# Attention of a local transformer layer: q's norm moved into the exponential, k's norm moved to VectorE, low halves of weights moved behind other work

## The chip, the cores and the metric

The kernel runs on the 8 cores of one Trainium2 chip. Each of the four batches goes to two cores, which repeat its work and differ in the half of the output's columns that they finish. The metric is the time of the slowest core in microseconds.

## The reference

Three blocks follow each other on `x` (128 rows of 512 for each batch): a cross attention over a context of 2048 rows, a causal attention with 8 heads, and a local transformer of 6 layers. The change is in the transformer alone, so only that is shown, in short:

```python
for i in range(6):
    x = attn_layer(shift_tokens(x), ...) + x
    x = ffn_layer(shift_tokens(x), ...) + x

def attn_layer(x, Wqkv, qs, ksc, Wo):          # 16 heads of 64
    q, k, v = split(x @ Wqkv)
    q = q / max(norm(q), 1e-12) * qs
    k = k / max(norm(k), 1e-12) * ksc
    q = q * cos * scale + rotate_half(q) * sin * scale
    k = k * cos / scale + rotate_half(k) * sin / scale
    return softmax(8 * q @ k.T + causal mask) @ v @ Wo

def ffn_layer(x, g, b, W1, b1, W2, b2):
    a, gate = split(layernorm(x) * g + b @ W1 + b1)
    return (a * gelu(gate)) @ W2 + b2
```

All is in float32, and the products are formed to float32's accuracy. The norm of q's row is one number for each row and head; so is the norm of k's row.

## The kernel before, in words

All engines run programs written out by hand, with a semaphore for each kind of step; an engine takes its steps in the order of its list, and a step that waits holds up all that stand behind it on that engine.

**Weights.** A layer reads 17 chunks of its weights (`CHUNKS`: six for q, k and v, numbers 0 to 5; two for the attention's output, 6 and 7; three pairs of gate and value, 8 to 13; three for the second matrix, 14 to 16). They pass through a ring of 12 slots; SyncE asks for a chunk when the chunk that held its slot has been used (L1236 to L1262). For the products with x on the left, chunks are parted into a high half in a reduced format, which ScalarE writes (`split_hi`, L1188), and a low half, the rest, which VectorE writes (`split_lo`, L1193, one of four pieces of 128 rows at a time). TensorE then forms three products for each piece (L1718, L1719, L1726). `SPLIT_HI` and `SPLIT_LO` say which pieces are written at which place of the engines' lists; numbers from 17 on are the next layer's chunks.

**Attention.** TensorE's list (`ATTENTION_PE`) is: products k0, q0, k1, q1 (k and q of the heads 0 to 7, called half 0, and of 8 to 15, called half 1), `turn 0` (the transposes of q's and k's rows of half 0, L1798), product v0, `scores 0` (L1807, L1813), product v1, `turn 1`, the transposes of the probabilities (`turn_probs`, L1821), `scores 1`, the products with the values (L1834) and the output's two chunks `out 0` and `out 1` (L1705). For each of k0, q0, k1, q1, numbered r = 0 to 3: ScalarE copies the rows (`straight`, L1324) and squares them (L1326); VectorE multiplies them by the cosines (L1492), GpSimd by the sines (`sines`, L1437); VectorE sums the squares (L1502), halves them (L1508), and takes one Newton step (L1523, L1527, L1531) on the inverse norm that ScalarE found with a logarithm and an exponential (L1331, L1335); VectorE adds the two parts of the rotation (L1517, L1518). Then the rows are multiplied by the inverse norm: k's rows by GpSimd (`keys`, L1447), q's rows by VectorE (`scale`, L1211). `turn` waits for both. The transposed q goes to SBUF by VectorE (`queries`, L1484), the transposed k by ScalarE (`keys`, L1344, L1345).

**Softmax.** The scores of half a come in two groups of four heads. VectorE takes the largest of each row and head (`max`, L1537) and its negative (`negate`, L1542); ScalarE forms four exponentials with that as bias and sums them on the way (`exp`, L1355); VectorE inverts the sums (L1547) and multiplies (`divide`, L1552).

**Behind the attention.** `out 1` forms columns 256 to 511 first; VectorE adds them to X (L1573) when they are done, TensorE shifts those rows by one (L1841), VectorE takes the moments (L1575 to L1582), ScalarE the inverse deviation (L1375, L1377), VectorE norms (L1588 to L1602). TensorE fills this time with 12 products that nothing reads (`keep_clock`, L1687, `WARM`), and then turns the normed rows (L1866). GpSimd makes the next layer's tables (L1427) behind its second `keys`. In the second half of a layer, TensorE forms gate 0, value 0, gate 1, then turns the hidden rows of 0 (L1885), which VectorE forms (L1620), and so on.

## Time and profile before

| | |
|---|---|
| time, median of 3 runs (lowest to highest) | 673.33 us (667.3 to 677.09) |
| profiled execution: its time | 671.82 us |
| profiled execution: span of the slowest core (core 0) | 669.7 us |
| spans of all cores | 655.3 to 669.7 us |
| mean granted TensorE clock of core 0 | 0.957 |
| the two attentions ahead of the transformer | 188 us |
| the six layers in order | 80.4, 83.6, 76.6, 81.8, 78.8, 80.5 us |
| busy on core 0: TensorE, VectorE, ScalarE, GpSimd | 586.3, 464.7, 368.8, 82.3 us |

The span runs from a core's first to its last instruction; the profiled execution's time is 2.1 us more than the span. The layers' borders are the starts of the first transposes of X (L1743). "Granted clock" is the share of full speed that TensorE had in a stretch, 1.00 being 2.4 GHz and 0.50 being 1.2 GHz, with values between for a stretch that holds some of each.

### The profile page before, as it was taken

To read this page: it belongs to the slowest core of one execution; us is meant where nothing else is said; L and a number is where in the kernel's file an instruction comes from. 1 tells how busy PE (TensorE), PEld (TensorE's weight loads), DVE (VectorE), ACT (ScalarE), POOL (GpSimd) and SP (SyncE) were. 2 spreads that over 40 slices of the span, in tenths; PEclk is the share of its full clock that TensorE was granted. 3 is DMA by queue.
4 is the path that set the end of the run, shared out by engine and by line. 5 is a ranking of instruction groups with operands and counts; after the bars stand their busy time and mean duration, and the time that the engine had idled before them with its cause. 6 is when DMAs were issued, how large, how long until landed. Compare 5 with 4: busy or idle time off the path is not lost.

```text
span 669.7 us, 9541 instructions; the slowest of 8 cores (655.3 to 669.7 us)
## 1 busy us (share of the span) xinstructions
PE 586.3 (88%) x3389; PEld 451.7 (67%) x3389; DVE 464.7 (69%) x930; ACT 368.8 (55%) x818; POOL 82.3 (12%) x79
## 2 busy tenths in 40 slices
PE   8999888998888789788898789977899878997878
PEld 4787655766666559666596558865588655876657
DVE  3756775865649775587858976679666887758760
ACT  3423685874447646466465836467364674556611
POOL 0100000005443000230004100031000400022000
PEclk8999898999989899978999989989899898998899
DMA  7416999957839347993499946896379944996000
GB/s 212 120 33 134 220 227 237 272 190 249 242 72 301 134 131 174 307 297 117 153 238 314 283 131 200 209 294 212 126 210 279 304 131 136 211 327 208 1 0 8
DMA packets 71835, 128.00 MB, mean 191 GB/s; under 512 B 7527, under 2 KB 20905, under 8 KB 70350
## 3 DMA queue, kind: packets, MB, share of 16 engines
q1 hardware_dynamic: 71790, 127.41, 67.0%
q8 instruction: 27, 0.44, 0.3%
q14 instruction: 18, 0.15, 0.1%
HBM read 113.89 MB, written 0.13 MB: 170 GB/s over the span
## 4 chain that ended last, share of the span: by engine, by line
PE 35%; DVE 21%; DMA 11%; issue 4%; ACT 1%; DVEq 0%; ACTq 0%
PE proj L1718 6%; PE proj L1719 6%; PE proj L1726 6%; DMA ring_raw<-in_L_ffn_W_dram 5%; PE proj L1705 3%; PE score L1705 3%; DVE ring_raw_as L1193 3%; DMA more<-in_L_ffn_W_dram 3%; DMA late<-in_L_ffn_W_dram 3%; DVE prob L1552 2%; DVE rowmax L1537 2%; DVE qkv_rows L1211 2%; DVE late_lo L1193 2%; PE proj L1687 2%; PE score L1813 2%
## 5 line engine op out<-in xcount | busy, mean ns | idle before, releaser
L1718 PE MATMUL proj<-ring_hi,xt 128*128 128x512 f32 (+1 forms) x288 | 115.2, 401 | 1.4 <-ACT xt L1308 0.5
L1193 DVE TENSOR_TENSOR ring_raw_as<-ring_raw,ring_hi 128x512 fp32r<-128x512 f32 (+1 forms) x152 | 88.9, 647 | 0.0
L1726 PE MATMUL proj<-ring_hi,xt 128*128 128x512 f32 (+1 forms) x288 | 76.1, 383 | 0.0
L1437 POOL TENSOR_TENSOR turned_half<-straight,cur_tab 128x512 f32<-128x512 f32 x24 | 37.4, 1569 | 312.4 <-ACT straight L1324 312.4
L1188 ACT CAST ring_hi<-ring_raw 128x1024 fp32r<-128x1024 f32 (+1 forms) x76 | 72.2, 991 | 6.0 <-DMA ring_raw<-in_L_ffn_W_dram 5.9
L1719 PE MATMUL proj<-ring_raw_as,xt 128*128 128x512 f32 (+1 forms) x176 | 68.2, 388 | 0.0
L1718 PEld LDWEIGHTS proj<-ring_hi,xt 128*128 128x128 f32 x288 | 56.0, 194 | 16.5 <-issue 4.0
L1726 PEld LDWEIGHTS proj<-ring_hi,xt 128*128 128x128 f32 x288 | 53.3, 191 | 9.3
L614 DVE TENSOR_REDUCE chunkmax<-score_a 128x1 f32<-128x512 f32 x64 | 43.4, 687 | 16.8 <-PE score_a L788 16.7
L1193 DVE TENSOR_TENSOR late_lo<-late,ring_hi 128x512 fp32r<-128x512 f32 (+1 forms) x88 | 53.0, 660 | 0.0
L494 ACT ACTIVATE prob_a<-score_a,rowmax_a 128x512 f32<-128x512 f32 x64 | 43.7, 692 | 12.2 <-DVE rowmax_a L618 12.2
L1188 ACT CAST ring_hi<-late 128x1024 fp32r<-128x1024 f32 (+1 forms) x44 | 43.1, 1013 | 2.0 <-DMA late<-in_L_ffn_W_dram 1.9
L1620 DVE TENSOR_TENSOR prob<-proj,straight 128x512 f32<-128x512 f32 (+1 forms) x18 | 11.4, 633 | 45.4 <-ACT straight L1387 17.1
L822 PE MATMUL turn_a<-ident,prob_a 128*128 128x128 f32 x256 | 41.7, 287 | 0.8 <-DVE probT_a L637 0.4
L1719 PEld LDWEIGHTS proj<-ring_raw_as,xt 128*128 128x128 f32 x176 | 34.2, 194 | 5.7
L1394 ACT COPY hidT<-turnb 128x512 f32<-128x512 f32 (+1 forms) x18 | 9.3, 516 | 51.1 <-PE turnb L1885 51.1
L822 PEld LDWEIGHTS turn_a<-ident,prob_a 128*128 128x128 f32 x256 | 30.3, 145 | 10.5 <-issue 6.9
L1355 ACT ACTIVATE prob<-score,negmax 128x128 f32<-128x128 f32 x96 | 34.2, 376 | 4.3 <-DVE negmax L1542 3.8
L301 POOL TENSOR_TENSOR ring_raw_as<-ring_raw,ring_hi 128x1024 fp32r<-128x1024 f32 x7 | 18.2, 2608 | 140.2 <-ACT ring_hi L471 140.2
L1719 PE MATMUL proj<-late_lo,xt 128*128 128x512 f32 (+1 forms) x88 | 34.4, 391 | 0.0
L1798 PE MATMUL turnb<-ident,qkv_rows 128*128 128x128 f32 x96 | 15.3, 312 | 19.4 <-DVE qkv_rows L1211 19.4
L1308 ACT CAST xt<-turnb 128x256 fp32r<-128x256 f32 x24 | 8.6, 373 | 39.3 <-PE turnb L1866 14.6
(251 smaller groups left out, 1266.0 us busy)
## 6 DMA issues: line engine op xcount, KB each, us to landing
ring_raw<-in_L_ffn_Wqkv_dram SPq DMA_DIRECT2D x24, 1024.0 KB, 7.6
ring_raw<-in_L_ffn_W_dram SPq DMA_DIRECT2D x18, 1024.0 KB, 17.6
late<-in_L_ffn_W_dram SPq DMA_DIRECT2D x12, 1024.0 KB, 15.8
late<-in_L_ffn_Wqkv_dram SPq DMA_DIRECT2D x10, 1024.0 KB, 7.7
ring_raw<-in_L_ffn_Wo_dram SPq DMA_DIRECT2D x6, 1024.0 KB, 12.1
ring_raw<-in_L_ffn_W_dram SPq DMA_DIRECT2D x8, 684.0 KB, 15.0
late<-in_L_ffn_Wo_dram SPq DMA_DIRECT2D x5, 1024.0 KB, 16.8
ring_raw_as<-ring_hi SPq DMA_DIRECT2D x16, 256.0 KB, 8.3
```

The lines of the kernel that those rows point to most:

```text
L301: ops.tensor_tensor(slot_lo[c][:, cols], slot_raw[c][:, cols], slot_hi[c][:, cols].bitcast(F32), ALU.subtract).then_inc(done, 1)
L494: nc.scalar.activation(prob[:, h % 2, 512 * c:512 * c + 512], score_bank(h, c), ACT.Exp, bias=rowmax[:, h % 2:h % 2 + 1], accum_out=sums[: ...
L614: nc.vector.tensor_reduce(chunkmax[:, h % 2, c:c + 1], score_bank(h, c), AX.X, ALU.max).then_inc(chunkmax_ready, 1)
L822: ins = nc.tensor.transpose(turnb[:, c % 2, t * P:(t + 1) * P], prob[:, h % 2, at:at + P], ident[:])
L1188: nc.scalar.copy(hi[high_slot(g)][:, ts, 0:n], raw[g % RING][:, ts, 0:n]).then_inc(hi_ready.sem, 1)
L1193: nc.vector.tensor_tensor(piece(lo, g, t), piece(raw, g, t), piece(hi, g, t).bitcast(F32), ALU.subtract).then_inc(lo_ready.sem, 1)
L1355: ins = nc.scalar.activation(prob[:, a, h], score[:, h], ACT.Exp, bias=negmax[:, a, h:h + 1], accum_out=psums[:, a, h:h + 1])
L1437: nc.gpsimd.tensor_tensor(turned_half[:, r % 2].rearrange("p (h d) -> p h d", h=HALF), straight[:, r % 2].rearrange("p (h d) -> p h d", h= ...
L1705: ins = nc.tensor.matmul(dst, rows(t)[r], raw[g % RING][r, t, cols], start=first and t == 0, stop=last and t == count - 1)
L1718: nc.tensor.matmul(dst, high(t)[r], hi[high_slot(g)][r, t, cols], start=first and t == 0, stop=False)
L1719: nc.tensor.matmul(dst, high(t)[r], lo[g % RING][r, t, cols], start=False, stop=False)
L1726: ins = nc.tensor.matmul(dst, low(t)[r], hi[high_slot(g)][r, t, cols], start=False, stop=last and t == count - 1)
```

## The change

- q's rows are no longer multiplied by their inverse norm. The scores of a row and head come out too large by q's norm. The exponential takes the inverse norm as a factor, read from SBUF (`scale=rnorm[...]`), and `negate` multiplies the largest score by it as well, which makes it an operation with two inputs that also waits for that norm.
- k's rows are multiplied by their inverse norm on VectorE instead of GpSimd: `keys 0` stands in front of `newton3 1`, `keys 1` behind `negate 0 0`. `turn` waits for q's rotation and k's scaled rows.
- The place `max1` of the low halves, between the copy of the first turned probabilities and the last two `invert` and `divide`, is gone. `div1` holds 1 piece (2 before), `p1` 7 (3), `wo` 3 (8), `ln` 11 (6).
- ScalarE copies v1 in front of k's second half instead of between two exponentials, and writes the high half `v1` behind the two `mix` copies.
- The 12 products that keep the clock are 9, in parts of 4, 3 and 2: the second part waits for the moments, the third for the inverse deviation.

```diff
-WARM = 12
+WARM_LN = (4, 3, 2)
...
-SPLIT_LO = {"x": [(5, 0), (5, 1), (5, 2), (5, 3)], "max0": [(8, 0), (8, 1)], "max1": [(8, 2), (8, 3), (9, 0)],
-    "div1": [(9, 1), (9, 2)], "p1": [(9, 3), (10, 0), (10, 1)], "wo": [(10, 2), (10, 3), (11, 0), (11, 1), (11, 2), (11, 3),
-    (12, 0), (12, 1)], "ln": [(12, 2), (12, 3), (13, 0), (13, 1), (13, 2), (13, 3)], "g0": [(17, 0), (17, 1)],
+SPLIT_LO = {"x": [(5, 0), (5, 1), (5, 2), (5, 3)], "max0": [(8, 0), (8, 1)], "div1": [(8, 2)],
+    "p1": [(8, 3), (9, 0), (9, 1), (9, 2), (9, 3), (10, 0), (10, 1)], "wo": [(10, 2), (10, 3), (11, 0)],
+    "ln": [(11, 1), (11, 2), (11, 3), (12, 0), (12, 1), (12, 2), (12, 3), (13, 0), (13, 1), (13, 2), (13, 3)],
+    "g0": [(17, 0), (17, 1)],
...
 ATTENTION_ACT = (...
-    ("keys", 1), ("exp", 0, 1), ("probs", 0), ("exp", 1, 0), ("values", 1),
-    ("exp", 1, 1), ("split", "v1"), ("mix", 0, 0), ("mix", 0, 1), ("probs", 1), ...)
+    ("values", 1), ("keys", 1), ("exp", 0, 1), ("probs", 0), ("exp", 1, 0),
+    ("exp", 1, 1), ("mix", 0, 0), ("mix", 0, 1), ("split", "v1"), ("probs", 1), ...)
 ATTENTION_DVE = (...
-    ("newton2", 1), ("newton3", 1), ("scale", 0), ("sums", 2), ("halve", 2), ("queries", 0), ("straight", 2),
+    ("newton2", 1), ("keys", 0), ("newton3", 1), ("sums", 2), ("halve", 2), ("queries", 0), ("straight", 2),
...
-    ("max", 0, 0), ("newton1", 3), ("newton3", 2), ("newton2", 3), ("negate", 0, 0), ("newton3", 3), ("rotate", 3),
-    ("scale", 1), ("max", 0, 1), ...
+    ("max", 0, 0), ("newton1", 3), ("newton3", 2), ("newton2", 3), ("negate", 0, 0), ("keys", 1), ("newton3", 3), ("rotate", 3),
+    ("max", 0, 1), ...
-    ("max", 1, 1), ("negate", 1, 1), ("probs", 0), ("split", "max1"), ("invert", 1, 0), ("divide", 1, 0),
+    ("max", 1, 1), ("negate", 1, 1), ("probs", 0), ("invert", 1, 0), ("divide", 1, 0),
...
-ATTENTION_POOL = (("sines", 0), ("sines", 1), ("keys", 0), ("sines", 2), ("sines", 3), ("keys", 1))
+ATTENTION_POOL = (("sines", 0), ("sines", 1), ("sines", 2), ("sines", 3))
...
                     ins = nc.scalar.activation(prob[:, a, h], score[:, h], ACT.Exp, bias=negmax[:, a, h:h + 1],
+                                               scale=rnorm[:, 2 * a + 1, h:h + 1],
...
                 dve.wait_ge(max_ready.sem, max_ready.at(l, n))
-                nc.vector.tensor_scalar(negmax[:, a, hs], rowmax[:, hs], -1.0, None, ALU.mult).then_inc(negmax_ready.sem, 1)
+                dve.wait_ge(newton_done.sem, newton_done.at(l, 2 * a + 2))
+                nc.vector.scalar_tensor_tensor(out=negmax[:, a, hs], in0=rowmax[:, hs], scalar=-1.0, in1=rnorm[:, 2 * a + 1, hs],
+                                               op0=ALU.mult, op1=ALU.mult).then_inc(negmax_ready.sem, 1)
...
             def turn_heads(a):
-                pe.wait_ge(q_scaled[a].sem, q_scaled[a].at(l, 1))
+                pe.wait_ge(rotated.sem, rotated.at(l, 2 * a + 2))
                 pe.wait_ge(k_scaled.sem, k_scaled.at(l, a + 1))
...
-            keep_clock(out_of("h0"), WARM)
+            keep_clock(out_of("h0"), WARM_LN[0])
+            pe.wait_ge(stats_ready.sem, stats_ready.at(l, 2))
+            keep_clock(out_of("h0"), WARM_LN[1])
+            pe.wait_ge(rstd_ready.sem, rstd_ready.at(l, 1))
+            keep_clock(out_of("h0"), WARM_LN[2])
```

## Rows read from the trace of the kernel before

**Rows 1.** The page's first part: busy time, share, instructions.
```profile
PE 586.3 (88%) x3389; PEld 451.7 (67%) x3389; DVE 464.7 (69%) x930; ACT 368.8 (55%) x818; POOL 82.3 (12%) x79
```

**Rows 2.** TensorE in time order: start, duration, engine, line, operation, count, idle ahead, releaser.
```profile
203.92 1.09 PE L1798 MATMUL turnb<-ident,qkv_rows 128*128 128x128 f32 x8 [1.67 <-DVE qkv_rows L1211]
...
287.37 1.97 PE L1798 MATMUL turnb<-ident,qkv_rows 128*128 128x128 f32 x8 [6.06 <-DVE qkv_rows L1211]
...
366.71 1.09 PE L1798 MATMUL turnb<-ident,qkv_rows 128*128 128x128 f32 x8 [1.81 <-DVE qkv_rows L1211]
...
525.65 1.09 PE L1798 MATMUL turnb<-ident,qkv_rows 128*128 128x128 f32 x8 [2.46 <-DVE qkv_rows L1211]
```

**Rows 3.** VectorE in time order, ahead of layer 2's first turn.
```profile
363.65 0.17 DVE L1527 TENSOR_TENSOR step_tmp<-step_tmp,ss 128x8 f32<-128x8 f32 x1
363.86 1.05 DVE L1531 SCALAR_TENSOR_TENSOR rnorm<-step_tmp,rnorm 128x8 f32<-128x8 f32 x1
365.01 1.64 DVE L1211 TENSOR_TENSOR qkv_rows<-qkv_rows,rnorm 128x512 f32<-128x512 f32 x1
```

**Rows 4.** GpSimd in time order, the same stretch.
```profile
363.84 1.04 POOL L1447 TENSOR_TENSOR qkv_rows<-qkv_rows,rnorm 128x512 f32<-128x512 f32 x1 [1.73 <-DVE rnorm L1531]
364.84 1.26 POOL L1437 TENSOR_TENSOR turned_half<-straight,cur_tab 128x512 f32<-128x512 f32 x1
```

**Rows 5.** ScalarE in time order, the same stretch: its copy of r = 2.
```profile
363.63 0.57 ACT L1324 COPY straight<-proj 128x512 f32<-128x512 f32 x1
```

**Rows 6.** Groups by line: shapes and count, busy us and mean ns, idle ahead.
```profile
L494 ACT ACTIVATE prob_a<-score_a,rowmax_a 128x512 f32<-128x512 f32 x64 | 43.7, 692 | 12.2 <-DVE rowmax_a L618 12.2
L1355 ACT ACTIVATE prob<-score,negmax 128x128 f32<-128x128 f32 x96 | 34.2, 376 | 4.3 <-DVE negmax L1542 3.8
L1387 ACT ACTIVATE straight<-proj 128x512 f32<-128x512 f32 x12 | 7.2, 600 | 2.9 <-PE proj L1726 2.8
```

**Rows 7.** VectorE in time order, layer 1, from the probabilities to the layer norm.
```profile
304.53 1.89 DVE L1193 TENSOR_TENSOR ring_raw_as<-ring_raw,ring_hi 128x512 fp32r<-128x512 f32 x3
...
315.03 0.42 DVE L1564 COPY mixT<-turnb 128x256 f32<-128x256 f32 x1 [3.38 <-PE turnb L1834]
315.37 4.54 DVE L1193 TENSOR_TENSOR ring_raw_as<-ring_raw,ring_hi 128x512 fp32r<-128x512 f32 x8
```

**Rows 8.** TensorE in time order, the same part of layer 1, then of layer 2.
```profile
307.38 0.63 PE L1821 MATMUL proj<-ident,prob 128*128 128x128 f32 x4 [1.96 <-DVE prob L1552]
308.19 0.80 PE L1821 MATMUL proj<-ident,prob 128*128 128x128 f32 x4 [0.19 <-DVE prob L1552]
...
320.30 0.70 PE L1841 MATMUL score<-X,shiftm 128*128 128x256 f32 x2 [1.93 <-DVE X L1573]
...
324.67 0.41 PE L1866 MATMUL turnb<-ident,turned_half 128*128 128x128 f32 x2 [0.65 <-DVE turned_half L1602]
...
396.05 0.70 PE L1841 MATMUL score<-X,shiftm 128*128 128x256 f32 x2 [1.93 <-DVE X L1573]
...
397.02 4.44 PE L1687 MATMUL proj<-mask,ident 128*128 128x512 bf16 x12
401.30 0.60 PE L1866 MATMUL turnb<-ident,turned_half 128*128 128x128 f32 x4
```

**Rows 9.** Stretches: length, then busy time by engine, granted clock, DMA share, GB/s.
```profile
307.00:314.00 7.00, 6.43 (x26) 5.12 (x28) 4.62 (x9) 2.69 (x4) 0.00 (x0) 0.76 0.03 5
...
396.00:401.30 5.30, 5.25 (x17) 2.43 (x18) 3.60 (x11) 0.50 (x2) 0.00 (x0) 0.68 0.56 176
...
525.60:530.90 5.30, 5.25 (x20) 4.15 (x20) 4.40 (x11) 3.12 (x7) 1.12 (x1) 0.68 0.99 273
```

**Rows 10.** Layer 2's first hidden rows on VectorE, and TensorE's turn of them.
```profile
408.30 0.69 DVE L1620 TENSOR_TENSOR prob<-proj,straight 128x512 f32<-128x512 f32 x1 [1.68 <-issue]
...
411.05 0.60 PE L1885 MATMUL turnb<-ident,prob 128*128 128x128 f32 x4
```

**Rows 11.** ScalarE's longest wait for a weight's transfer, layer 1.
```profile
278.96 1.05 ACT L1188 CAST ring_hi<-ring_raw 128x1024 fp32r<-128x1024 f32 x1 [4.62 <-DMA ring_raw<-in_L_ffn_W_dram]
```

32 lines of the change are left out of this document (12 added, 20 removed).

## The prediction

> **What bounds the kernel now.** I read the page's busy shares first [rows 1]: TensorE works 88% of the span and VectorE 69%, so the time is TensorE's own work plus the gaps in it, and the change takes nothing from TensorE but 3 short products a layer. So I went to TensorE in time order and asked in each layer which gaps it has and what ends them. Four places return in all six layers. (a) Ahead of `turn 0` it idles, 1.67 us in layer 0, 6.06 in layer 1, 1.81 in layer 2 and 2.46 in layer 4; layers 3 and 5 lie between layers 4 and 1. The releaser is each time VectorE's scaling of q's rows [rows 2]. (b) Ahead of the turned probabilities of half 1 it idles 1.96 us for the `divide` [rows 8]; on VectorE three low halves stand in front of it [rows 7]. (c) Inside `out 1` it idles 1.93 us for the addition to X [rows 8], which stands behind eight low halves [rows 7]. (d) Ahead of the layer norm's transposes it idles 0.65 us in layer 1, while in layer 2 its own 12 filling products run until they start [rows 8]. The chain of waits runs over these same steps. A gap has a second price: behind some of them the granted clock falls. Over the 5.3 us from `turn 0` of layer 4 it was 0.68, over `out 0` of layer 1 0.76, over the filling products of layer 2 0.68 [rows 9]; in full speed's terms these stretches lose 0.32 x 5.3 = 1.7, 0.24 x 7 = 1.7 and 1.7 us.
>
> **(a) The start of turn 0.** On VectorE `newton2 1` ends at 363.82 in layer 2; then `newton3 1` takes 1.05 us and the scaling of q 1.64 [rows 3]. Neither is its own work: GpSimd multiplies k's rows from 363.84 to 364.88 and starts its next `sines` at 364.84, for 1.26 us [rows 4], and the two VectorE operations end just behind the one, and half a microsecond behind the other. The two engines block each other where both read two inputs. The Trainium skill (SBUF — State Buffer, section "SBUF: two separate sides") says that of a VectorE operation with two SBUF inputs and a GpSimd one, whichever starts first holds the shared ports for its whole length and the other waits. The trace agrees; by the same rule `newton3 1` will wait for `sines 2`, which is in the sum below at nothing.
> After the change `keys 0` starts at about 363.85 and takes 0.69 us, the length of such a product undisturbed [rows 10], so it ends at 364.5. GpSimd can't disturb it: its `keys` is gone, and `sines 2` waits for ScalarE's copy, which ends at 363.63 + 0.57 = 364.20 [rows 5], 0.35 us after `keys 0` started. So `turn 0` may start 366.71 - 364.5 = 2.2 us earlier, but not before product q1 has ended, which is the whole idle time in layers 0 and 2. Sum: 1.67 + 1.81 + 4 x 2.2 = **12.3 us**. What is late next: `newton3 1` now stands behind `keys 0` and is blocked by `sines 2` until about 365.7; all behind it still comes 0.9 us earlier than now, since the scaling ended at 366.6. The 0.9 is less than 2.2, but product v0 stands between `turn 0` and `scores 0` and covers the difference.
> In half 1, `keys 1` for `scale 1` is the same work on the same engine, the GpSimd product that held `newton3 3` is gone, and turn 1 follows product v1 without a gap: nothing on the path. `negate` with two inputs: 0.15 to 1.05 us are the ends that its kind shows, free and blocked (the blocked one is in [rows 3]); only `negate 0 1` meets GpSimd's tables, and TensorE is at turn 1 then, so I take nothing and keep 0.9 x 6 = 5.4 us for the range.
>
> **(b) The place max1.** Three low halves, from 304.53 to the next operation at 306.34, are 1.8 us [rows 7], all of them on the way to the `divide` that TensorE waits for. Without them `invert 1 0` follows the copy of probabilities directly; its exponentials are long done. 6 x 1.8 = **10.8 us**. Against it stands the factor. An exponential with its bias read from SBUF took 692 ns at 512 columns, one function of the same size without such an operand 600 [rows 6]; so an operand read from SBUF costs 92 ns. The 96 exponentials [rows 6] get a second one. Bounds: nothing, if ScalarE's slack takes it all, and 96 x 0.092 = 8.8 us. ScalarE runs three groups of four and a copy nearly without a pause up to the last `invert`; each group grows by 0.37 us, the first two have some 0.5 us of slack between them, so I take 0.6 us a layer, **-3.6 us**. The Trainium skill (ScalarE: Activation LUTs, section "What ACT_TABLE_LOAD costs") gives about 93 ns for each such operand, which speaks against the change by the same amount; by that rule, the trace agrees.
>
> **(c) Behind it.** `p1` now holds 7 low halves, 7 x 0.6 = 4.2 us at the pace of [rows 7], and stands ahead of `mix 1 1`. From the start of the last turned probabilities (308.19) VectorE needs 0.65 for the transposes, 0.6 for the copy and 4.2, so the mix may be copied 5.45 us after it; at full clock TensorE would have it ready after about 5.15. That is 0.3 us late: **-1.8 us** for six layers. Layer 1 took 315.03 - 308.19 = 6.84 us at clock 0.76 [rows 7 to 9], so there it isn't in the way. Then `wo`: 3 low halves for 8. From the mix to the shift of rows are 320.30 - 315.03 = 5.27 us, 1.93 of them TensorE's idle time [rows 7, 8]. Copy, three low halves and the addition need 0.42 + 1.8 + 0.42 = 2.6 us, less than the 3.34 that TensorE works, so the whole idle time goes: 6 x 1.93 = **11.6 us**. The low halves don't vanish. Five more stand behind the layer norm, 3 full pieces and 2 narrower ones, about 2.7 us. They are covered: VectorE idles 1.68 us ahead of the first hidden rows, which end at 408.99, and TensorE wants them at 411.05 [rows 10]; 2.7 - 1.68 = 1.0 us late against 2.06 of slack. If that cover is short by x, each layer pays x.
>
> **(d) The filling products.** In layer 2 the shift is followed by the transposes 401.30 - 396.05 = 5.25 us later, in layer 1 324.67 - 320.30 = 4.37 [rows 8]. Layers 2, 3 and 4 are of the first kind. With 4, then 3 behind the moments and 2 behind the deviation, even at half clock (0.36 us each) the last ends with VectorE's norm. 3 x 0.88 = **2.6 us**.
>
> **Sum.** 12.3 + 10.8 - 3.6 - 1.8 + 11.6 + 2.6 = 31.9 us without any change of clock. The clock: it fell behind `turn 0` in layers 1, 3, 4 and 5, and over `out 0` in layers 0, 1, 3 and 5. The idle ahead of `turn 0` shrinks to 0.3 us in layer 4 and stays near 3.9 in layer 1; that ahead of the turned probabilities to about 0.2. If it all comes back but in layer 1's first place, it is 3 x 1.25 (ScalarE's copy of k is late by the rest of the 1.7) + 4 x 1.7 = 10.5 us. I count half, 5.2, since the attention keeps TensorE only three quarters busy and a fall may move elsewhere. 31.9 + 5.2 = 37. Against the profiled execution's own 671.8 us (1.5 below the median of 673.3) that is **635 us**.
>
> **Rivals.**
> 1. The clock comes back everywhere: 671.8 - 42.4 = 629; with ScalarE's factor covered as well, 626. For it: the gaps that go are those in front of the falls. Against: layer 2 has the same 1.96 gap, holds the clock over `out 0` and loses it at the filling products, so gap and fall aren't tied closely. Chance 0.18 for under 630.
> 2. The clock gets worse: nine filling products with pauses in place of twelve without, and the first product behind them starts at half speed. Six times 1.5 us, and nothing back elsewhere: 671.8 - 31.9 + 9 = 649. For it: the pauses add about 0.7 us idle. Against: the 1.93 us pause ahead of them is gone. Chance 0.13.
> 3. The transfers take it back. ScalarE waits up to 4.62 us for a chunk at `rot0`, with all behind it [rows 11]. If each of five layers loses 2.5 us more there: 635 + 12.5 = 648. Against: that chunk's request and its use both hang on the product phase, whose length doesn't change, and the transfer engines idle 0.97 of 7 us before it [rows 9]. Chance 0.07.
> 4. `sines 2` gets the ports first. It needs ScalarE's copy 0.35 us earlier than now; then `keys 0` waits up to 1.26 us [rows 4] in six layers: 635 + 7.6 = 643. Chance 0.05.
> 5. Little changes: the five moved low halves push the first hidden rows past TensorE's turn and further waits follow in the product phase. To leave less than 13.5 us of gain they would have to cost 4 us a layer, more than the 2.7 they last. Chance 0.05, and 0.03 for the change doing less than it says in other ways, at 660 to 673.
> 6. Slower: the factor makes the exponential itself slow. No row shows one with both bias and factor read from SBUF. To turn 37 us into a loss of 13.5 it would have to cost 50 us over 96 exponentials, 0.53 us each, from 376 ns to 900 [rows 6]; at 0.6 us it gives 692. Nothing but the missing row speaks for it. Chance 0.02.
>
> **Numbers.** My forecast's own case (630 to 642) has 0.47. The range takes in the whole return with ScalarE's cost covered and the bounds on the low side (622), and rivals 2 to 4 on the high side (651). Differences under 2% (13.5 us) are what a measurement of this kernel can't tell from none; faster than that (under 659.8) are all but rivals 5 and 6: 0.90; within it 0.08; slower 0.02.
>
> **What would show it.** Idle ahead of `turn 0` under 0.4 us in layers 0, 2 and 4, and VectorE's `keys 0` at 0.69 us: (a) right. The four exponentials of a group 0.37 us longer: the factor. Idle ahead of the turned probabilities near 0.3 with VectorE's `divide` ending 1.2 to 1.8 us sooner after `max 1 0`: (b). No idle between `out 1` and the shift, and the first hidden rows ahead of TensorE's turn: (c). From shift to transposes 4.4 us in all of layers 0 to 4: (d). Granted clock of core 0 above 0.957: the clock's part. Wrong it would be if `keys 0` showed more than 1.2 us, if new idle time stood ahead of `turn` of the hidden rows, or if ScalarE's wait at `rot0` grew.

## The result, and the profile after

The changed kernel takes 629.57 us (median of 4 runs, 626.29 to 632.21) against 675.21 for the kernel before beside it; the ratio is 0.939 with a 95% interval of 0.928 to 0.950. Some executions are longer, with the cores of one die at a lower granted clock; medians here take in all executions, ratios leave those out. The forecast was 635 us in a range of 622 to 651, with 0.90 on faster. The profiled execution took 632.21 us against the 671.8 from which the sum was made: 39.6 us less, where the sum said 37. That the total is near does not make its terms right: below, one step counted at nothing had a price, one term subtracted cost nothing, one was half of what it should be, one came out at its number for another reason, and the slowest core kept waits that another one lost.

The page's busy times and its chain of waits:

```profile
PE 570.1 (91%) x3371; PEld 443.1 (70%) x3371; DVE 456.0 (72%) x930; ACT 378.0 (60%) x818; POOL 66.1 (10%) x67
...
PE 49%; ACT 7%; DMA 6%; DVE 5%; issue 2%; DVEq 0%; ACTq 0%
```

These lines are core 7's, the slowest now; those of [rows 1] are core 0's, the slowest before. TensorE's busy time went from 586.3 to 570.1 between the two, and on core 0 itself to 561.0, with only 18 products fewer: the stages below show that most of this is products that no longer run at half clock. In the chain, VectorE's share was 21% before and is 5% now, TensorE's was 35% and is 49%. ScalarE's rose from 1% to 7%, 5% of it in the exponential; in the kernel below without the factor the exponential has 1%.

The spans of the cores ask for a second look. Core 0 has 609.4 us at a mean granted clock of 0.994, core 7 has 629.6 us at 0.975. Before, core 0 was the slowest with 669.7 us at clock 0.957, and core 7 had 658.0. Core 0 gained 60 us, of which 5.6 lie ahead of the transformer, where nothing was changed; core 7 gained only 28. Since the metric is the slowest core, the kernel shows 40 us where the mean of the eight spans fell by 43.4.

I cut each layer into six stages at products of TensorE that return in all layers, and read their starts from TensorE's time-ordered view on all 8 cores. Times are us for one layer; "least" is the shortest of all layers and cores, a layer that nothing disturbs, and the mean also has clock and waits in it.

| stage | before, least / mean | after, least / mean | mean gain, 6 layers |
|---|---|---|---|
| first products of the layer to turn 0 | 14.55 / 15.63 | 12.65 / 13.37 | 13.6 |
| turn 0 to turn 1 | 8.59 / 9.34 | 8.56 / 8.91 (median 8.83) | 2.6 |
| turn 1 to turned probabilities, half 1 | 9.48 / 9.49 | 7.92 / 7.93 | 9.4 |
| from there to the shift of rows | 11.23 / 12.19 | 9.75 / 9.76 | 14.6 |
| shift to the layer norm's transposes (layers 0 to 4) | 4.36 / 4.74 | 4.26 / 4.27 | 2.5 |
| product phase, to the next layer (layers 1 to 4) | 27.31 / 27.36 | 27.34 / 27.37 | -0.4, with layer 0 |

The gain of the fifth stage has layer 5's in it too. Layer 0's product phase is longer in both kernels, 29.33 and 29.72 us in the mean. The gains sum to 42.3 us; the 1.1 that is left of 43.4 lies ahead of the first layer and behind the last layer norm. An undisturbed layer fell from 75.5 to 70.8 us (the second stage taken at its median), 28.6 us for six layers with five norms; the other 13.7 are clock and waits. Below, a stage is named by its two ends.

Layer 2 of core 0 after, TensorE in time order (start, duration, engine, line, operation, tiles, shape, count, idle ahead and releaser), to be read beside [rows 2, 8]:

```profile
338.66 1.03 PE L1792 MATMUL turnb<-ident,qkv_rows 128*128 128x128 f32 x8
...
355.43 0.63 PE L1815 MATMUL proj<-ident,prob 128*128 128x128 f32 x4 [0.15 <-DVE prob L1546]
356.85 0.63 PE L1815 MATMUL proj<-ident,prob 128*128 128x128 f32 x4 [0.80 <-DVE prob L1546]
...
365.19 0.59 PE L1835 MATMUL score<-X,shiftm 128*128 128x256 f32 x2
...
366.05 1.03 PE L1681 MATMUL proj<-mask,ident 128*128 128x512 bf16 x4
367.55 1.25 PE L1681 MATMUL proj<-mask,ident 128*128 128x512 bf16 x5 [0.47 <-DVE meanvar L1576]
369.45 0.81 PE L1864 MATMUL turnb<-ident,turned_half 128*128 128x128 f32 x4 [0.65 <-DVE turned_half L1596]
```

Turn 0 has no idle time ahead of it, where this layer had 1.81 us and others 1.67 to 6.06 [rows 2]. The 1.96 ahead of the turned probabilities [rows 8] have become 0.15 and 0.80, and the 1.93 ahead of the shift [rows 8] are gone. The filling products, split in groups, leave 0.47 and 0.65.

### The profile page after: what moved, and what is told of

It is laid out like the page before. It is cut to its first block, busy times and chain, and to the rows that moved or that the text cites. A ratio compares the mean times of both kernels' runs of the same rounds, so it can differ in the third digit from the quotient of the medians.

```text
span 629.6 us, 9505 instructions; the slowest of 8 cores (609.4 to 629.6 us)
## 1 busy us (share of the span) xinstructions
PE 570.1 (91%) x3371; PEld 443.1 (70%) x3371; DVE 456.0 (72%) x930; ACT 378.0 (60%) x818; POOL 66.1 (10%) x67
## 4 chain that ended last, share of the span: by engine, by line
PE 49%; ACT 7%; DMA 6%; DVE 5%; issue 2%; DVEq 0%; ACTq 0%
PE proj L1712 10%; PE proj L1713 9%; PE proj L1720 9%; PE proj L1699 6%; PE score L1699 6%; ACT prob L1348 5%; DMA ring_raw<-in_L_ffn_W_dram 3%; DMA more<-in_L_ffn_W_dram 3%; PE score L1807 2%; PE turnb L1792 2%; PE proj L1728 1%; PE turnb L1883 1%; PE turnb L1828 1%; PE turnb L1864 1%; DVE prob L1546 1%
## 5 line engine op out<-in xcount | busy, mean ns | idle before, releaser
L1431 POOL TENSOR_TENSOR turned_half<-straight,cur_tab 128x512 f32<-128x512 f32 x24 | 35.5, 1482 | 305.9 <-ACT straight L1317 305.8
L615 DVE TENSOR_REDUCE chunkmax<-score_a 128x1 f32<-128x512 f32 x64 | 43.4, 686 | 19.0 <-PE score_a L789 18.9
L1348 ACT ACTIVATE prob<-score,negmax,rnorm 128x128 f32<-128x128 f32 x96 | 42.9, 466 | 0.8 <-DVE negmax L1535 0.5
L1713 PE MATMUL proj<-late_lo,xt 128*128 128x512 f32 (+1 forms) x88 | 35.7, 407 | 0.0
L1301 ACT CAST xt<-turnb 128x256 fp32r<-128x256 f32 x24 | 8.9, 373 | 37.2 <-PE turnb L1737 12.7
L500 ACT COPY probT_a<-turn_a 128x512 f32<-128x512 f32 x32 | 19.2, 599 | 15.9 <-PE turn_a L823 15.8
```

What stands on the lines that cost most here:

```text
L500: nc.scalar.copy(probT[:, c], turnb[:, c % 2]).then_inc(pT_act, 1)
L615: nc.vector.tensor_reduce(chunkmax[:, h % 2, c:c + 1], score_bank(h, c), AX.X, ALU.max).then_inc(chunkmax_ready, 1)
L1348: ins = nc.scalar.activation(prob[:, a, h], score[:, h], ACT.Exp, bias=negmax[:, a, h:h + 1], scale=rnorm[:, 2 * a + 1, h:h + 1], accum_ou ...
L1431: nc.gpsimd.tensor_tensor(turned_half[:, r % 2].rearrange("p (h d) -> p h d", h=HALF), straight[:, r % 2].rearrange("p (h d) -> p h d", h= ...
L1713: nc.tensor.matmul(dst, high(t)[r], lo[g % RING][r, t, cols], start=False, stop=False)
```

## The experiments

All eight cores run each kernel. Where no ratio is given there was one run, or the runs lay too far apart. The runs came from three chips: the first four experiments from the first, the next four kernels from the second, the last four from the third. A ratio is to the kernel before on the same chip. Stages are compared across chips too, by the least of all layers and cores or by a median where the text says so. "After" is always the trace of the result above.

### Undo the part with the norms

GpSimd scales k's rows again and VectorE q's, and the exponential has no factor. The low halves and the filling products stay as changed.

```diff
-    ("newton2", 1), ("keys", 0), ("newton3", 1), ("sums", 2)
+    ("newton2", 1), ("newton3", 1), ("scale", 0), ("sums", 2)
...
-ATTENTION_POOL = (("sines", 0), ("sines", 1), ("sines", 2), ("sines", 3))
+ATTENTION_POOL = (("sines", 0), ("sines", 1), ("keys", 0), ("sines", 2), ("sines", 3), ("keys", 1))
...
-                                               scale=rnorm[:, 2 * a + 1, h:h + 1],
```

> The changed kernel with its norm part undone: k's rows scaled by GpSimd, q's by VectorE, no factor in the exponential; low halves, ScalarE's order and filling products stay as changed. Theory (each part's gain is the gap it closes): an undisturbed layer gets 1.87 us longer from its first transposes to turn 0 (12.68 back to 14.55), 0.2 us shorter from turn 0 to turn 1 (8.83 to 8.6) and about 0.2 shorter from turn 1 to the turned probabilities of half 1 (7.93 to 7.7), since the exponentials lose the factor; the gap ahead of turn 0 returns and with it falls of the clock behind it: 6 x 1.5 = 9 us plus 0 to 8 us of clock, 638 to 646 us. Rival (the norm part gave nothing, the shorter way to turn 0 was fewer waits for weights in that execution): 626 to 632 us and 12.7 us to turn 0 in the undisturbed layers.

Measured: 645.27 us, ratio 0.964 [0.957, 0.972] to the kernel before; the whole change had 0.939. The first stage is 14.55 us at least again, as in the kernel before. TensorE in layer 2 of core 1:

```profile
352.08 1.10 PE L1799 MATMUL turnb<-ident,qkv_rows 128*128 128x128 f32 x8 [1.75 <-DVE qkv_rows L1212]
```

and VectorE ahead of it:

```profile
349.23 1.05 DVE L1532 SCALAR_TENSOR_TENSOR rnorm<-step_tmp,rnorm 128x8 f32<-128x8 f32 x1
350.39 1.64 DVE L1212 TENSOR_TENSOR qkv_rows<-qkv_rows,rnorm 128x512 f32<-128x512 f32 x1
```

The two durations are those of [rows 3], and they come back with GpSimd's product. So step (a) is what takes the idle time in front of turn 0. Turn 1 to turned probabilities is 7.68 here against 7.92 after, and from there to the shift 9.29 against 9.75: without the factor both are shorter.

### Undo the places of the low halves

```diff
-SPLIT_LO = {..., "div1": [(8, 2)], "p1": [(8, 3), (9, 0), ...
+SPLIT_LO = {..., "max1": [(8, 2), (8, 3), (9, 0)], "div1": [(9, 1), (9, 2)], "p1": [(9, 3), ...
...
-    ("negate", 1, 1), ("probs", 0), ("invert", 1, 0)
+    ("negate", 1, 1), ("probs", 0), ("split", "max1"), ("invert", 1, 0)
```

> The changed kernel with the old places of the low halves (three at max1, eight ahead of the layer norm). Theory: from turn 1 to the turned probabilities of half 1 9.5 us in place of 7.93, from there to the shift of rows 11.2 us where the clock holds and 12.9 where it falls in place of 9.76, the product phase stays 27.36: 6 x (1.6 + 1.5) = 18.6 us plus 0 to 10 us of clock, 648 to 658 us; the clock falls again over out 0 or over the filling products. Rival (the gaps come from the norm part's engines and the low halves were covered): under 635 us.

Measured: 663.28 us, ratio 0.985 [0.976, 0.994]; the expected 648 to 658 us are missed on the high side. TensorE in layer 2 of core 0:

```profile
373.63 1.94 PE L1814 MATMUL proj<-ident,prob 128*128 128x128 f32 x8 [1.96 <-DVE prob L1545]
...
385.82 0.70 PE L1834 MATMUL score<-X,shiftm 128*128 128x256 f32 x2 [1.93 <-DVE X L1566]
...
386.96 3.63 PE L1680 MATMUL proj<-mask,ident 128*128 128x512 bf16 x9
```

Both gaps are back to the hundredth [rows 8], and turn 1 to turned probabilities is 9.73 against 7.92: three low halves are worth 1.8 us. The time alone says too much against this kernel: its slowest core in the profiled execution, core 5, and its neighbour core 4 lost about 10 us ahead of the transformer, where the edit changes nothing, at a granted clock of 0.81 (the row is in the last section). The mean of the eight spans, over the executions that count for the ratio, is 658.1 us for the kernel before on this chip, 648.0 here and 631.2 with the norms undone, so the places are the larger part of the change. The granted clock falls again behind the first gap, on the same core:

```profile
373.60:380.60 7.00, 6.88 (x40) 5.74 (x40) 4.43 (x8) 3.00 (x6) 0.00 (x0) 0.80 0.06 15
```

and over the same seven microseconds of core 0 after it does not (columns as in [rows 9]):

```profile
356.80:363.80 7.00, 6.82 (x44) 5.76 (x45) 6.79 (x12) 5.06 (x8) 0.00 (x0) 1.00 0.25 65
365.00:370.30 5.30, 4.17 (x20) 2.08 (x18) 3.60 (x11) 0.87 (x4) 0.00 (x0) 1.00 0.59 206
```

The second row is the filling products, at 0.68 before [rows 9] and at full clock now.

This kernel also has the nine filling products in three groups where the clock is low. In the layer above they end in one piece, 3.63 us long:

```profile
385.82:390.40 4.58, 4.58 (x13) 1.96 (x14) 3.35 (x11) 0.50 (x2) 0.00 (x0) 0.63 0.41 121
```

From the shift to the transposes it has 4.60 us here and never more in any layer, where twelve products at a low clock took 5.24 in the kernel before. 30 of the 40 layers are at 4.57 to 4.60.

### Leave out the factor alone

This kernel leaves q's norm out of the exponential, so its scores are not q's normed ones; all else is the changed kernel.

```diff
-                                               scale=rnorm[:, 2 * a + 1, h:h + 1],
```

> The changed kernel without the factor in the exponential, which leaves q's norm out of the scores (the largest score is still multiplied by it). Theory: each of the 96 exponentials takes 376 ns in place of 466, ScalarE's chain from turn 1 on gets shorter: 0.4 to 0.8 us a layer between turn 1 and the shift of rows, 2.4 to 4.8 us in all, 625 to 628 us. Rival (ScalarE's slack covers the factor): stage lengths unchanged within 0.1 us, and no difference in time.

Its five times run from 625.0 to 684.6 (median 634.0), too far apart to show 4 us. The stages of the trace do show them. ScalarE's exponentials from 250 to 600 us, shapes kept apart (busy us, mean ns), without the factor:

```profile
L1348 ACT ACTIVATE prob<-score,negmax 128x128 f32<-128x128 f32 x80 | 28.4, 367 | 2.6 <-DVE negmax L1534 2.0
```

and with it:

```profile
L1348 ACT ACTIVATE prob<-score,negmax,rnorm 128x128 f32<-128x128 f32 x80 | 35.8, 466 | 0.7 <-DVE negmax L1535 0.5
```

An exponential costs 99 ns more in this view. Turn 1 to turned probabilities is 7.69 without and 7.92 with, from there to the shift 9.30 and 9.75: 0.23 + 0.45 = 0.68 us a layer, 4.1 us in all.

### Twelve filling products in one piece again

```diff
-            keep_clock(out_of("h0"), WARM_LN[0])
-            pe.wait_ge(stats_ready.sem, stats_ready.at(l, 2))
-            keep_clock(out_of("h0"), WARM_LN[1])
-            pe.wait_ge(rstd_ready.sem, rstd_ready.at(l, 1))
-            keep_clock(out_of("h0"), WARM_LN[2])
+            keep_clock(out_of("h0"), 12)
```

> The changed kernel with the 12 filling products in one run, without the two waits between them. Theory (the length of the filling mattered only where the clock had fallen ahead of it): with the clock held they last 2.6 us and end ahead of VectorE's norm, 4.3 us from the shift to the transposes in all layers as with nine, same time. Rival (three products fewer and the waits gave the 0.9 us): 5.2 us in some layers. Second rival (the pauses are what keeps the rest of the clock): granted clock of the cores without waits for weights differs from 0.992.

Measured: 626.4 us (one run). TensorE in layer 2 of core 0:

```profile
368.89 0.59 PE L1835 MATMUL score<-X,shiftm 128*128 128x256 f32 x2
...
369.76 2.75 PE L1681 MATMUL proj<-mask,ident 128*128 128x512 bf16 x12
373.16 0.80 PE L1860 MATMUL turnb<-ident,turned_half 128*128 128x128 f32 x4 [0.65 <-DVE turned_half L1596]
```

Twelve products take 2.75 us, where the same twelve took 4.44 [rows 8], and the stage is 4.27 us in every layer, as with nine in three groups. The split does nothing here, at full clock; what it does at a low one stands under the places above. Nothing speaks for the second rival: the highest mean clock of a core is 0.992 here and 0.994 in the changed kernel. What made the stage long was half clock, and with both gaps ahead of it gone no layer has it.

### The unchanged kernel, VectorE's newton step first, and ScalarE's weight copies later

These ran on one chip. The first is the changed kernel as it is. The second puts `newton3 1` ahead of `keys 0`, the third moves ScalarE's copies of weights behind its rows, the fourth is both.

```diff
-    ("newton2", 1), ("keys", 0), ("newton3", 1), ("sums", 2)
+    ("newton2", 1), ("newton3", 1), ("keys", 0), ("sums", 2)
```

```diff
-ATTENTION_ACT = (("rows", 0), ("split", "rot0"), ("norms", 0), ("rows", 1), ("split", "rot1"),
-    ("norms", 1), ("split", "rot3"), ("rows", 2), ("rows", 3), ("norms", 2),
+ATTENTION_ACT = (("rows", 0), ("norms", 0), ("rows", 1), ("split", "rot0"),
+    ("norms", 1), ("split", "rot1"), ("rows", 2), ("rows", 3), ("split", "rot3"), ("norms", 2),
```

> The changed kernel again, as the measure for the two beside it: 626 to 633 us; undisturbed stage lengths 12.65, 8.83, 7.93, 9.76, 4.27 and 27.36 us.

> The changed kernel with newton3 1 ahead of keys 0. Theory (newton3 1, blocked by sines 2 for 1.25 us, holds up sums 2, halve 2 and so ScalarE's copy of k, for which scores 0 waits): newton3 1 takes 0.15 us, keys 0 starts 0.1 us later and is still ahead of sines 2, 12.65 us to turn 0 stay, from turn 0 to turn 1 8.6 us in place of 8.83; 1.4 us in all, too little for the time to show. Rival (keys 0 now loses the ports): more than 1.2 us for keys 0 and 13.9 us to turn 0.

> The changed kernel with the three high halves rot0, rot1 and rot3 one place later in ScalarE's list (rot0 behind the second rows, rot1 behind the second norms, rot3 behind the fourth rows). Theory (what is left between 12.65 and the mean of 13.4 us ahead of turn 0 is ScalarE waiting at rot0 for chunk 8, with the norms queued behind it): a wait of up to 3.8 us shrinks to about 1, the mean way to turn 0 falls to 12.7 to 13.0, undisturbed layers stay at 12.65; the slowest core gains 2 to 6 us against the control. Rival (the loss has another cause, or chunk 9 takes chunk 8's part at rot3): mean way to turn 0 above 13.2 and no difference in time.

> The high halves one place later and newton3 1 ahead of keys 0. Theory: both gains, the 0.24 us from turn 0 to turn 1 in each undisturbed layer (8.83 to 8.6) and the waits at rot0: 3 to 7 us under the control. Rival: as for the two parts, no difference.

Measured: 637.09 us for the unchanged kernel, above its expected 626 to 633, ratio 0.941 [0.935, 0.947]; 631.39 (one run) with the newton step first; 629.98, ratio 0.934 [0.929, 0.939], with the copies later; 630.90, ratio 0.936 [0.930, 0.942], with both.

The newton step first. After, on VectorE of core 0, layer 2:

```profile
337.66 0.69 DVE L1489 TENSOR_TENSOR qkv_rows<-qkv_rows,rnorm 128x512 f32<-128x512 f32 x1
338.27 1.25 DVE L1523 SCALAR_TENSOR_TENSOR rnorm<-step_tmp,rnorm 128x8 f32<-128x8 f32 x1
...
340.15 0.77 DVE L1500 TENSOR_SCALAR ss<-ss 128x8 f32<-128x8 f32 x1
```

With the order turned round, core 7, the same place:

```profile
342.12 0.17 DVE L1523 SCALAR_TENSOR_TENSOR rnorm<-step_tmp,rnorm 128x8 f32<-128x8 f32 x1
342.20 0.69 DVE L1489 TENSOR_TENSOR qkv_rows<-qkv_rows,rnorm 128x512 f32<-128x512 f32 x1
...
343.72 0.34 DVE L1500 TENSOR_SCALAR ss<-ss 128x8 f32<-128x8 f32 x1
```

GpSimd's sines start at 338.15 after, between the two operations, and block the newton step (1.25 for 0.17) and the halving behind it (0.77). In the second kernel the newton step is through before they start at 342.54. That shortens turn 0 to turn 1 from 8.84 to 8.55 us (medians), 0.29 a layer. How it reaches TensorE stands in ScalarE's rows of the changed kernel, core 0:

```profile
340.95 0.21 ACT L1324 ACTIVATE lnbuf<-ss 128x8 f32<-128x8 f32 x1 [0.92 <-DVE ss L1500]
...
341.97 0.58 ACT L1338 COPY kD<-turnb 64x512 f32<-64x512 f32 x1
```

ScalarE waits 0.92 us for the halved sums, its copies of k's turned rows stand behind that, and TensorE's scores start at 342.70, when the last copy is through. The times of the pair with the later copies (629.98 without, 630.90 with the newton step first) can't show these 1.7 us: their intervals reach over 3 us to either side. In that pair the stages don't carry the gain over either: from turn 0 to turn 1 the median falls by 0.10 us only, 8.84 to 8.74 where 8.6 was expected, and the mean grows from 8.97 to 9.10. So the 0.29 holds for the edit alone.

The copies later. Waits of ScalarE for a weight's transfer (us in total, times, longest), in the unchanged kernel on core 5:

```profile
ACT ring_hi L1189 <- DMA ring_raw<-in_L_ffn_W_dram: 3.3, 1, 3.3
ACT ring_hi L1189 <- DMA more<-in_L_ffn_W_dram: 2.0, 1, 2.0
```

and with the copies later, on core 7, which has the longest of the eight:

```profile
ACT ring_hi L1189 <- DMA ring_raw<-in_L_ffn_W_dram: 1.3, 1, 1.3
```

Summed over the eight cores these waits were about 17 us in the unchanged kernel and are 2.2 with the copies later. The edit leaves the requests for the chunks where they were; ScalarE asks for them later, with its rows and norms no longer behind a copy that can't start. But the expectation missed its stage: the mean way to turn 0 is 13.32 us against 13.67 in the unchanged kernel on this chip, where 12.7 to 13.0 was expected, and from turn 0 to turn 1 the mean is 8.97 against 8.90. Half of the 3 us between the two traces' mean spans lies in the product phases, which the edit doesn't touch. The two ratios, 0.941 and 0.934, differ by 0.007, some 5 us, and their intervals overlap; the means of the eight spans differ by 1.7 us. So a gain is likely and small, and its size is not shown.

### One place at a time: max1 alone, in the kernel before

From the kernel before, `max1`'s three low halves go behind the `divide`; the eight in `wo` stay.

```diff
...
-    "max1": [(8, 2), (8, 3), (9, 0)], "div1": [(9, 1), (9, 2)], "p1": [(9, 3), (10, 0), (10, 1)], ...
+    "div1": [(8, 2)], "p1": [(8, 3), (9, 0), (9, 1), (9, 2), (9, 3), (10, 0), (10, 1)], ...
...
-    ... ("probs", 0), ("split", "max1"), ("invert", 1, 0), ...
+    ... ("probs", 0), ("invert", 1, 0), ...
```

> The kernel before with one part of the change alone: the low halves at max1 emptied into p1 (and one of div1's), the eight ahead of the layer norm stay, norms as before. Theory: from turn 1 to the turned probabilities of half 1 7.69 us in place of 9.49; from there to the shift of rows 0.3 to 0.5 longer where the clock holds (11.24 to about 11.6), and the clock holds there more often, as the 1.96 us gap is gone; 6 x 1.4 = 8.4 us plus up to 6 of clock: 657 to 665 us. Rival (moved low halves are only paid later): 7.7 and 13 us, same time as before.

Measured: 659.05 us, ratio 0.978 [0.972, 0.984]. Turn 1 to turned probabilities falls from 9.48 to 7.68, the same 1.80; from there to the shift rises from 11.23 to 11.98. TensorE, core 0:

```profile
373.50 0.63 PE L1821 MATMUL proj<-ident,prob 128*128 128x128 f32 x4 [0.62 <-DVE prob L1552]
...
384.25 0.70 PE L1841 MATMUL score<-X,shiftm 128*128 128x256 f32 x2 [2.25 <-DVE X L1573]
```

The 0.75 has two parts. The gap between the two turned probabilities is 0.62, where it was 0.19 [rows 8]: the first `divide` now comes early, and the second waits for ScalarE's exponentials. And the gap ahead of the shift grows from 1.93 to 2.25, which is the mix that is 0.3 us late behind seven low halves, with eight more behind it. This alone is worth 1.80 - 0.75 = 1.05 us in an undisturbed layer. The clock comes on top: from the turned probabilities to the shift all 48 layers take 11.98 to 12.00 us, so none falls over `out 0`. The fall does not simply vanish, though. With the second gap still there, the stage with the filling products is at 5.24 us or more in 27 of 40 layers, against 17 in the kernel before.

### More low halves behind the layer norm

```diff
-    "wo": [(10, 2), (10, 3), (11, 0)], "ln": [(11, 1), ...
+    "wo": [], "ln": [(10, 2), (10, 3), (11, 0), (11, 1), ...
```

> The changed kernel with the last three low halves ahead of the layer norm moved behind it too (none ahead, 14 behind). Theory: TensorE bounds the way to the shift, so 9.76 us stay; behind the norm 1.8 us more are too much for the cover: first hidden rows 2.8 us later than in the kernel before against 2.06 of slack, the product phase grows from 27.36 to about 28.1. Rival (the cover is larger than that): 27.36 stay.

Measured: 642.5 us (one run). The product phase is 28.22 us at least, 0.88 longer, as expected. TensorE, layer 2 of core 6:

```profile
384.87 0.63 PE L1883 MATMUL turnb<-ident,prob 128*128 128x128 f32 x4 [0.70 <-DVE prob L1614]
```

This is the cover that step (c) rested on, with its edge. With five low halves more than before the hidden rows end in time and the phase keeps its 27.3 us; with eight more TensorE waits 0.70 for them.

### ScalarE's order of before

```diff
-    ("values", 1), ("keys", 1), ("exp", 0, 1), ("probs", 0), ("exp", 1, 0),
-    ("exp", 1, 1), ("mix", 0, 0), ("mix", 0, 1), ("split", "v1"), ...
+    ("keys", 1), ("exp", 0, 1), ("probs", 0), ("exp", 1, 0), ("values", 1),
+    ("exp", 1, 1), ("split", "v1"), ("mix", 0, 0), ("mix", 0, 1), ...
```

> The changed kernel with ScalarE's old order (v1 copied between the last two exponentials, high half v1 ahead of the two mix copies). Theory (ScalarE is on the path from turn 1 on, so each copy in it shows): the last turned probabilities come 0.5 us later and out 0 up to 1 us, 0.5 to 1.0 us more from the first turned probabilities to the shift of rows (9.76 to 10.3 to 10.8). Rival (VectorE's seven low halves bound that stage): 9.76 stay.

Measured: 641.95 us (one run). Core 0:

```profile
366.67 0.63 PE L1815 MATMUL proj<-ident,prob 128*128 128x128 f32 x4 [0.15 <-DVE prob L1546]
368.45 1.09 PE L1815 MATMUL proj<-ident,prob 128*128 128x128 f32 x4 [1.16 <-DVE prob L1546]
```

The second gap is 1.16 against 0.80 after. The stage to the shift is 10.12 us in 39 of 48 layers (10.25 in one) against 9.76, 0.36 more. The other eight take 11.70 to 11.81: behind a gap of 1.16 us the clock falls again over `out 0`, and the layer shown is one of them:

```profile
366.67:373.67 7.00, 5.84 (x23) 4.96 (x24) 5.56 (x10) 4.56 (x10) 0.00 (x0) 0.76 0.07 27
```

So the mean is 10.40, and 0.64 us a layer lies within the 0.5 to 1.0 that were expected. The prediction gave the moved steps of ScalarE no term. They are worth 6 x 0.64 = 3.8 us, 2.2 of them without the clock, which the factor would otherwise have cost on top of its 4.1.

### Fill the gap instead of removing it

The kernel before, with six filling products ahead of the turned probabilities of half 1, and nothing else.

```diff
             def turn_probs(a, g):
                 dst = turn_bank(l, f"p{a}{'ab'[g]}")
+                if a == 1 and g == 0:
+                    keep_clock(dst, 6)
```

> The kernel before with six filling products (1.3 us at full clock) in the 1.96 us gap ahead of the turned probabilities of half 1, nothing else. Theory (the idle gap there makes the clock fall over out 0 or over the filling products behind it): the stage from there to the shift takes 11.24 us in nearly all layers in place of a mean of 12.19, that from shift to transposes 4.37 in place of 4.74; 6 to 8 us faster, 664 to 668 us. Rival (the falls hang on the whole attention's activity): mean above 12 us and same time.

Measured: 668.03 us, ratio 0.988 [0.982, 0.995]. TensorE works 1.47 us in the place of the gap, and over `out 0` behind it core 0 has (first row; the second is the filling products of the norm):

```profile
389.40:396.40 7.00, 6.81 (x44) 5.76 (x45) 5.30 (x10) 4.54 (x7) 0.00 (x0) 1.00 0.25 60
...
399.80:405.20 5.40, 5.31 (x17) 2.63 (x18) 3.46 (x12) 0.50 (x2) 0.00 (x0) 0.68 0.39 108
```

From the turned probabilities to the shift is 11.33 us in every layer of every core, against a mean of 12.19 before: 0.86 x 6 = 5.2 us. VectorE's order has not changed and the 1.9 us ahead of the shift still stand, so this is clock alone, and the gap of 1.96 is what lost it. The second row has the other fall: with the first gap filled, the filling products run at 0.68 in this layer, behind the 1.94 ahead of the shift. They do so in 21 of 40 layers, 17 in the kernel before, and that stage's mean rose from 4.74 to 4.83. The product phase is also 0.8 us longer in this kernel (28.16 in the median), as in others on this chip, so its total says less than its stages. A filled gap keeps the clock up to the next gap; a removed one gives its own length too.

## Why the prediction was right or wrong

**(a) Turn 0: right, at nearly its size.** `keys 0` shows the 0.69 us that was read from [rows 10], and turn 0 follows product q1. An undisturbed layer gained 14.55 - 12.65 = 1.90 us, bounded by that product as in the sum's layers 0 and 2, not VectorE's 2.2. The stage gave 13.6 us with the waits and clock in it, for 12.3; without them it is 6 x 1.90 = 11.4. The Trainium skill (SBUF — State Buffer, section "SBUF: two separate sides") has two-input VectorE operations and GpSimd's locked out by whichever starts first; by that rule, the trace agrees, `keys 0` running undisturbed with the sines starting 0.49 us after it. The 96 `keys` of the eight cores all took 0.69.
The step that put the blocked `newton3 1` at nothing missed. It takes 1.25 us, the halving behind it 0.77, and the copies that depend on them came late enough to make turn 0 to turn 1 0.24 us longer than 8.59, with the order turned round 0.29 shorter. I had followed the delay on VectorE up to product v0, which "covers the difference", and not across to ScalarE, whose copies of k stand behind the norm of the halved sums. The price is 6 x 0.24 = 1.4 us.

**(b) max1 and the factor: both near their size.** Three low halves are worth 1.80 us, taken out of the kernel before and put back into the changed one, forecast 1.8. The factor costs 4.1 us, forecast 3.6. In the page's groups an exponential went from 376 ns [rows 6] to 466, 90 ns for a read operand where I had 92 from another function:

```profile
L1348 ACT ACTIVATE prob<-score,negmax,rnorm 128x128 f32<-128x128 f32 x96 | 42.9, 466 | 0.8 <-DVE negmax L1535 0.5
```

The Trainium skill (ScalarE: Activation LUTs, section "What ACT_TABLE_LOAD costs") gives about 93 ns for one; the trace is near it with 90 ns over the whole span and 99 from 250 to 600 us. Where the cost lands I had not seen: a third of it before half 1's first turned probabilities, the rest between them and the second, where TensorE idles 0.80 us.

**(c) Behind it: the gap went, and the mix's lateness cost nothing.** The whole 1.93 us disappeared: from the turned probabilities to the shift is 11.23 with the old places and 9.30 with the new ones and no factor. The mix did come late as forecast. On VectorE, layer 2 of core 0, its copy before (turned probabilities at 385.62) and after (at 356.85):

```profile
390.78 0.42 DVE L1564 COPY mixT<-turnb 128x256 f32<-128x256 f32 x1 [1.69 <-PE turnb L1834]
...
362.34 0.42 DVE L1558 COPY mixT<-turnb 128x256 f32<-128x256 f32 x1
```

That is 5.16 us behind them before and 5.49 after, 0.3 later. Yet the term of -1.8 us for it is 0 here; the lateness shows, as 2.25 for 1.93, only where eight low halves stand behind the mix. With three behind it VectorE needs 2.6 us where TensorE works 3.34, the prediction's own numbers, and those 0.7 us to spare hide the 0.3. I subtracted it and forgot the cover. The cover of the five moved low halves held, with a product phase of 27.34 for 27.31.

**(d) The filling products: right number, mostly for another reason.** The stage gave 2.5 us for a forecast 2.6, but twelve products in one piece give the same 4.27. My step was "even at half clock the last ends with VectorE's norm". The kernel with the old places tests it at a granted clock of 0.63: 4.60 us, 0.33 over 4.27 and 0.64 under the 5.24 of twelve products. So the split saves most of the loss where the clock is low, but in the changed kernel it is nowhere low, and the 2.5 us belong to the clock.

**The clock: mis-sized, half of what it gave.** I counted 5.2 of 10.5 us and argued that a fall may move elsewhere. From the turned probabilities to the shift the mean was 0.95 above the least and is 0.01 now (5.7 us), and from turn 0 to turn 1 the mean was 0.75 above and is 0.08 above its median of now (4.0 us, with waits in it). That is 9.7 beside (d)'s, near the full return that stood as rival 1. The case against it was "layer 2 has the same gap and holds the clock over `out 0`, so gap and fall aren't tied closely". All cores together show what this overlooked. In the kernel before a layer nearly always falls in just one of two places: of the 40 layers with both stages, 22 fall over `out 0` (12.7 to 12.9 us) and keep 4.37 over the filling products, 14 hold `out 0` at 11.24 and fall over the filling products (5.24), 3 fall in both and 1 in neither. Layer 2 of core 0 is of the second kind. Filling or removing the first gap takes away every fall over `out 0`, and the filling products then fall in 21 and 27 layers for 17: some falls did move, as I had argued. With both gaps gone there is none in either place, and that is the case that the change makes. Why a layer falls at the first place or at the second is not settled.

**Why it is still 629.6 and not 620.** Core 0, with 0.8 us of waits for weights in the six layers and a clock of 0.994, went to 609.4. Core 7 set the time, with two waits on ScalarE:

```profile
276.44 1.05 ACT L1189 CAST ring_hi<-ring_raw 128x1024 fp32r<-128x1024 f32 x1 [3.84 <-DMA ring_raw<-in_L_ffn_W_dram]
...
420.75 1.05 ACT L1189 CAST ring_hi<-more 128x1024 fp32r<-128x1024 f32 x1 [3.08 <-DMA more<-in_L_ffn_W_dram]
```

and what TensorE shows behind the second:

```profile
427.09 1.26 PE L1792 MATMUL turnb<-ident,qkv_rows 128*128 128x128 f32 x8 [2.44 <-issue]
428.01 0.77 PE L1712 MATMUL proj<-ring_hi,xt 128*128 128x512 f32 x1
428.58 0.63 PE L1713 MATMUL proj<-late_lo,xt 128*128 128x512 f32 x1
429.00 0.63 PE L1712 MATMUL proj<-ring_hi,xt 128*128 128x512 f32 x1
```

The gap costs 2.44 us, and the products behind it start 0.57 and then 0.42 apart instead of 0.23, at half clock. This is rival 3's place. It did not grow: the same waits summed to about 46 us over the eight cores before and 31 after. But the sum took its gaps from core 0 and met on another core what remains of them. Which core has them changed from profile to profile.

**The other rivals.** 2 (the clock worse for split filling products): the stage is 4.27 in the mean, though the pauses of 0.47 and 0.65 us are there. 4 (the sines first): `keys` is 0.69 in all 96 cases. 5: the hidden rows were in time; the kernel with three more shows where they would not be, at 0.9 us a layer and not 4. 6 (the exponential slow): 466 ns, not 900.

## What to carry to other kernels

Price a gap in TensorE with the clock that falls behind it, and look at all layers and cores before deciding that gap and fall aren't tied: here a gap of 1.96 us cost its length and nearly a microsecond more in the mean layer, and a fall that was spared at the first gap often came behind the second. A new operand of ScalarE, a moved low half and a blocked port could each be priced from one row to a tenth of a microsecond, if the row was of the same kind; beside the clock, the two steps that missed were a delay followed on one engine only, and a delay subtracted where there was room for it. And where the metric is the slowest of eight cores, read the gaps of several: the one that was slowest before need not be it after.

## What the runs showed of the hardware

The granted clock has a level between full and half speed that the traces before and after don't have. The unchanged kernel ran a dense stretch on core 2 of the second chip with no idle time and a mean granted clock of 0.81:

```profile
333.20:347.60 14.40, 14.37 (x57) 11.47 (x56) 10.59 (x25) 7.74 (x15) 4.46 (x3) 0.81 1.01 307
```

In the trace after, core 7, the same stage of the same layer:

```profile
340.97:353.65 12.68, 12.56 (x57) 9.86 (x57) 9.97 (x24) 7.70 (x15) 3.86 (x3) 1.00 1.02 303
```

Inside the slow stretch products start evenly 0.26 us apart, in full clock 0.23:

```profile
344.47 0.43 PE L1712 MATMUL proj<-ring_hi,xt 128*128 128x512 f32 x1
344.74 0.43 PE L1713 MATMUL proj<-ring_raw_as,xt 128*128 128x512 f32 x1
345.00 0.43 PE L1712 MATMUL proj<-ring_hi,xt 128*128 128x512 f32 x1
```

The even spacing speaks for a slower rate and against a mixture of full and half speed, which would show 0.23 and 0.42. It cost 1.7 us in this stage, and it reached product phases too, up to 29.8 us for 27.36. The same kernel has 629.6 us in the result and 637.1 on the second chip; that pair differs in waits too, so the level's part in it is not shown. What brings it on was not tried. The starts lie about an eighth further apart where the clock is a fifth lower, which suggests that at full clock these products aren't paced by the clock alone.

All four cores of its die had 0.81 to 0.84 over this stretch, the other four 0.95 to 1.00. The Trainium skill (TensorE: Matmul & The Clock Gate, section "Seeing it yourself") has a current limiter that takes a whole die to 13/16 of the clock when three of its cores run dense products. The level, 0.81, agrees. The extent does not hold in every trace: with the old places of the low halves, on the first chip, cores 4 and 5 had it for 50 us in which cores 6 and 7 of the same die stood at 1.00. Cores 4 and 6:

```profile
120.00:170.00 50.00, 48.12 (x473) 32.34 (x473) 32.67 (x65) 33.56 (x86) 2.35 (x1) 0.81 0.75 223
120.00:170.00 50.00, 46.36 (x482) 32.60 (x481) 35.48 (x62) 33.07 (x81) 10.20 (x4) 1.00 0.71 216
```

And in the trace after all eight cores ran at 1.00 from 341 to 354 us. There the measurements decide.

The second surprise is how small an operation the ports can hold up: the halving of 128x8 elements, which reads a single tile and takes 0.16 us when free, took 0.77 beside GpSimd's second `sines` and ended with it, at 340.92 and 340.89 us. Here operations of 8 columns had to be kept out of its way too.
